# A Mamba layer beside a ternary feed-forward layer on eight cores: signs dealt out by item, the output projection split around the last feed-forward eighth, and two states in one VectorE product

**Profile.** One profiled execution on the slowest core, in us unless ns is written; L12 is line 12 of the kernel. 1 busy time (PEld: TensorE's weight loads), 2 busy tenths in 40 slices (PEclk: granted clock), 3 DMA queues, 4 the chain that ended last, 5 costly groups with the idle time before them and its releaser, 6 DMA issues.

```text
span 5040.9 us, 63454 instructions; the slowest of 8 cores (5009.3 to 5040.9 us)
## 1 busy us (share of the span) xinstructions
PE 4653.6 (92%) x21076; PEld 2086.6 (41%) x21504; DVE 4208.0 (83%) x2437; ACT 3232.4 (64%) x3022; POOL 524.8 (10%) x889
## 2 busy tenths in 40 slices
PE   6989978899998899999999999999999999999999
PEld 3434433344443344444444444444444444444434
DVE  7876468788997899899899999999999999989800
ACT  5655578899996898699689456456446446533311
POOL 1111100000001000100100111110110010011111
PEclk9999989999999999999999999999999999999999
DMA  9877988888668767766866688543453453369976
GB/s 240 198 173 166 224 214 198 209 201 207 217 208 246 224 202 229 241 207 204 254 214 202 216 186 183 160 134 117 138 138 117 134 142 117 130 171 193 186 139 101
DMA packets 317056, 930.11 MB, mean 185 GB/s; under 512 B 47040, under 2 KB 112320, under 8 KB 307008
## 3 DMA queue, kind: packets, MB, share of 16 engines
q0 software_dynamic: 123200, 422.63, 37.6%
q1 hardware_dynamic: 193536, 503.38, 31.9%
HBM read 787.33 MB, written 251.27 MB: 206 GB/s over the span
## 4 chain that ended last, share of the span: by engine, by line
PE 60%; ACT 11%; DMA 11%; issue 9%; DVE 8%; SPq 0%; ACTq 0%; DVEq 0%; POOL 0%; POOLq 0%
PE PG L861 53%; PE PY L911 5%; DVE xb L1071 3%; DMA dnf<-early 3%; DMA guf<-early 3%; ACT early L1252 2%; DMA zsp<-stage 2%; ACT dA L1317 2%; DVE xb L1066 2%; ACT L1269 1%; ACT L1317 1%; ACT early L1296 1%; DMA big<-ygsp 1%; ACT early L1299 1%; ACT small L1269 1%
## 5 line engine op out<-in xcount | busy, mean ns | idle before, releaser
L861 PE MATMUL PG<-big,ring 128*128 128x512 bf16 x17749 | 4077.3, 385 | 202.2 <-ACT small L1269 47.0
L861 PEld LDWEIGHTS PG<-big,ring 128*128 128x128 fp8e4 (+1 forms) x18128 | 1783.7, 99 | 2389.5 <-issue 342.4
L1071 DVE TENSOR_TENSOR_SCAN xb<-dA,xb 128x2048 bf16<-128x2048 f32 x512 | 2263.1, 4420 | 204.2 <-ACT dA L1317 203.2
L1317 ACT ACTIVATE dA<-mid,a_sb 128x2048 f32<-128x2048 bf16 x512 | 1023.2, 2000 | 92.6 <-DVE xb L1071 87.6
L1080 DVE TENSOR_TENSOR xb<-xb,tab 128x2048 bf16<-128x2048 bf16 x512 | 624.0, 1219 | 0.1
L1283 ACT ACTIVATE stage<-PG 128x512 f32<-128x512 f32 (+1 forms) x160 | 108.7, 679 | 739.0 <-PE PG L861 604.9
L911 PE MATMUL PY<-xb,identb 128*128 128x512 bf16 x2010 | 514.8, 382 | 44.1 <-DVE xb L1080 41.6
L1269 ACT ACT_TABLE_LOAD x256 | 328.4, 1283 | 302.4 <-PE PG L861 297.0
L1252 ACT ACTIVATE early<-early 128x1024 fp8e4<-128x1024 f32 x384 | 395.4, 1045 | 186.8 <-DMA guf<-early 102.6
L1066 DVE TENSOR_TENSOR xb<-mid,tab 128x2048 bf16<-128x2048 bf16 x384 | 465.1, 1211 | 6.3 <-DVE mid L1050 6.1
L1317 ACT ACT_TABLE_LOAD x320 | 410.6, 1283 | 59.5 <-DVE xb L1071 54.4
(11 more groups left out here) (83 smaller groups left out, 1730.7 us busy)
## 6 DMA issues: line engine op xcount, KB each, us to landing
early<-wgu SPq DMA_DIRECT2D x256, 512.0 KB, 6.1
ring<-guf POOLq DMA_DIRECT2D x256, 512.0 KB, 5.3
ring<-win POOLq DMA_DIRECT2D x128, 512.0 KB, 8.6
early<-wd SPq DMA_DIRECT2D x128, 512.0 KB, 5.7
ring<-dnf POOLq DMA_DIRECT2D x128, 512.0 KB, 5.8
guf<-early SPq DMA_DIRECT2D x256, 128.0 KB, 6.2
mid<-xsp SPq DMA_DIRECT2D x64, 512.0 KB, 7.3
outT<-stage POOLq DMA_DIRECT2D x128, 256.0 KB, 6.2
```

The source lines that it names most:

```text
L861: mm = e.matmul(out, w[:, o + k * 128:o + (k + 1) * 128], rhs[k], start=(k == 0), stop=(k == len(rhs) - 1))
L1071: e.tensor_tensor_scan(xb[:, g % 4, :], dA[:, g % 2, :], xb[:, g % 4, :], 0.0, ALU.mult, ALU.add).then_inc(S["scan"], 1)
L1317: e.activation(dA[:, g % 2, :], delta[:, i % 2, :], AF.Exp, scale=a_sb[:, i % KDI, s:s + 1]).then_inc(S["exp"], 1)
```

**Timings so far.**

| what | us |
|---|---|
| time before, median of 3 | 5055.91 (5053.67 to 5546.42) |
| profiled execution, its own time | 5042.46 |
| its span (slowest core) | 5040.9 |
| TensorE matmul busy | 4653.6 (92%) |
| VectorE busy | 4208.0 (83%) |
| ScalarE busy | 3232.4 (64%) |

**Computes.**

```python
xn = layernorm(x)                                   # x: [2048, 2048] on each core
# state-space branch (DI = 4096 channels, 16 states)
x, z  = split(xn @ in_proj.T)
x     = silu(causal_conv4(x) + conv_b)
dt, B, C = split(x @ x_proj.T)
delta = softplus(dt @ dt_proj.T + dt_b)             # [2048, 4096]
h_t   = h_{t-1} * exp(delta_t * A) + delta_t * B_t * x_t     # for each channel and state
y_t   = sum_over_states(h_t * C_t) + x_t * D
ssm   = (y * silu(z)) @ out_proj.T
# feed-forward branch (H = 8192), ternary weights
xq    = quantize(rms_norm(xn))
p     = silu(xq @ sign(W_g).T) * (xq @ sign(W_u).T)
out   = x + ssm + p @ sign(W_d).T
```

**Change tried.**

1. Signs: the count due at each slot now follows the item of the slot before: 20/20 = 1 for z, 30/20 for a gate/up item of block 0, 17/20 for one of a later block, 46/20 for a down item of block 0, 54/20 for one of a later block. Before it was 61/64, then 3/2, 2 and 7/5 of a sign per slot.
2. The last feed-forward block stands between the two halves of "oa", and the slots of the moving operand are dealt out to suit.
3. VectorE's product with B for states g and g+1 is one instruction of 128x4096 elements with the other factor broadcast over the pair, and so is the product with C. Both are issued in odd slots; TensorE sums two states at a time, in even slots.

```diff
--- before.py
+++ after.py
@@ -41,9 +41,10 @@
 
 ITEMS = [("x", p, j) for p in range(2) for j in range(KDI)]
 ITEMS += [("z", p, j) for p in (1, 0) for j in range(KDI)]
-for k in range(8):
+for k in range(7):
     ITEMS += ffn(k)
-ITEMS += [("oa", p, m) for p in range(2) for m in range(16)] + [("ob", 0, m) for m in range(16)]
+ITEMS += [("oa", 0, m) for m in range(16)] + ffn(7) + [("oa", 1, m) for m in range(16)]
+ITEMS += [("ob", 0, m) for m in range(16)]
 INDEX = {item: n for n, item in enumerate(ITEMS)}
 N_X = 2 * KDI
 N_TAIL = 16
@@ -215,18 +216,24 @@
     return "dn", (r - 128) // 4, h * 4096 + (r % 4) * 1024
 
 
+def sign_schedule():
+
+    due, d, left = [], EARLY_SIGNS, 0
+    for g in range(SP):
+        kinds = [ITEMS[n] for n in at_slot(g - 1)] if g else []
+        kind, k = (kinds[0][0], kinds[0][1]) if kinds else ("none", 0)
+        left += {"z": 20, "gu": 30 if k == 0 else 17, "dn": 46 if k == 0 else 54, "none": 30}[kind]
+        d, left = min(N_SIGN, d + left // 20), left % 20
+        due.append(d)
+    return due
+
+
+SIGNS_DUE = sign_schedule()
+assert SIGNS_DUE[SP - 4] == N_SIGN
+
+
 def signs_due(g):
-    if g < 0:
-        return EARLY_SIGNS
-    if g < 64:
-        d = EARLY_SIGNS + (g + 1) * 61 // 64
-    elif g < 97:
-        d = EARLY_SIGNS + 61 + (3 * (g - 63)) // 2
-    elif g < 112:
-        d = EARLY_SIGNS + 110 + 2 * (g - 96)
-    else:
-        d = 192 + (7 * (g - 111)) // 5
-    return min(N_SIGN, d)
+    return EARLY_SIGNS if g < 0 else SIGNS_DUE[g]
 
 
 def sign_pieces(g):
@@ -276,7 +283,14 @@
 
 
 
-Q_SLOT = 2
+def q_slot(k):
+    return 1 if k == 7 else 2
+
+
+def p_slots(k):
+    return (2, 0) if k == 7 else (0, 1)
+
+
 X_SLOT = {("x", 0): (0, 1), ("x", 1): (2, 0), ("z", 1): (2, 0), ("z", 0): (1, 0), ("oa", 0): (2, 0), ("oa", 1): (1, 2)}
 
 
@@ -293,12 +307,13 @@
 add_load(1, "xn", 0, SUB_AT[INDEX["z", 1, 8], 1])
 add_load(0, "xn", 1, SUB_AT[INDEX["z", 1, 31], 1])
 add_load(2, "q", 0, SUB_AT[INDEX["z", 1, 31], 0])
-for k in range(1, 8):
+for k in range(1, 7):
     add_load(2, "q", k % 4, DONE[INDEX["gu", k - 1, 31]])
-add_load(2, "yg", 0, DONE[INDEX["gu", 7, 31]])
-add_load(0, "yg", 1, DONE[INDEX["dn", 7, 15]])
-add_load(1, "yg", 2, DONE[INDEX["dn", 7, 15]])
-add_load(2, "yg", 3, SUB_AT[INDEX["oa", 0, 15], 0])
+add_load(2, "yg", 0, DONE[INDEX["gu", 6, 31]])
+add_load(0, "yg", 1, DONE[INDEX["dn", 6, 15]])
+add_load(1, "q", 3, DONE[INDEX["dn", 6, 15]])
+add_load(1, "yg", 2, DONE[INDEX["gu", 7, 31]])
+add_load(2, "yg", 3, DONE[INDEX["dn", 7, 15]])
 add_load(0, "yb", 0, DONE[INDEX["oa", 1, 9]])
 add_load(3, "yb", 1, DONE[INDEX["oa", 1, 11]])
 add_load(1, "yb", 2, SUB_AT[INDEX["oa", 1, 15], 0])
@@ -326,9 +341,10 @@
 NEEDS = {}
 for part, k in ((("x", 1, 0, 0), 0), (("x", 1, 0, 1), 1), (("z", 0, 0, 0), 2), (("z", 0, 0, 1), 3)):
     NEEDS[INDEX[part[:3]], part[3]] = k
-for k in range(8):
+for k in range(7):
     NEEDS[INDEX["gu", k, 0], 0] = 4 + k
-for part, k in ((("oa", 0, 0, 0), 12), (("oa", 0, 0, 1), 13), (("oa", 1, 0, 0), 14), (("oa", 1, 0, 1), 15),
+for part, k in ((("oa", 0, 0, 0), 11), (("oa", 0, 0, 1), 12), (("gu", 7, 0, 0), 13), (("oa", 1, 0, 0), 14),
+                (("oa", 1, 0, 1), 15),
                 (("ob", 0, 0, 0), 16), (("ob", 0, 0, 1), 17), (("ob", 0, 0, 2), 18), (("ob", 0, 0, 3), 19)):
     NEEDS[INDEX[part[:3]], part[3]] = k
 
@@ -485,7 +501,7 @@
             return big[:, 16 * s:16 * s + n, :].rearrange("p a b -> p (a b)")
 
         def p_unit(k, u):
-            return x_slot(u // 16, u % 16)
+            return x_slot(p_slots(k)[u // 16], u % 16)
 
         def stage_of(e):
             if ev_wide(e):
@@ -833,7 +849,7 @@
                 if kind in ("x", "z", "oa"):
                     return [x_slot(X_SLOT[kind, a][s], k) for k in range(16)]
                 if kind == "gu":
-                    return [x_slot(Q_SLOT, k) for k in range(16)]
+                    return [x_slot(q_slot(a), k) for k in range(16)]
                 if kind == "dn":
                     return [p_unit(a, u) for u in range(32)]
                 own = [yb1[:, k, :] if s == 1 else x_slot((0, 3, 1, 2)[s], k) for k in range(15)]
@@ -939,13 +955,15 @@
             for g in range(G + 1):
                 i, q = g // HS, g % HS
                 if g >= 1 and q == 0:
+                    states_sum(g - 2)
                     states_sum(g - 1)
                 if 1 <= q <= 4 and i + 1 < KDI:
                     dt_proj(i + 1, q - 1)
                 for n in at_slot(g):
                     for nn, s in subs_now(n):
                         part(nn, s)
-                if q > 0:
+                if q > 0 and q % 2 == 0:
+                    states_sum(g - 2)
                     states_sum(g - 1)
             for n in range(len(ITEMS) - N_TAIL, len(ITEMS)):
                 for nn, s in subs_now(n):
@@ -1050,8 +1068,9 @@
                 e.tensor_tensor(dxb0, delta[:, i % 2, :], xcl, ALU.mult).then_inc(S["dx"], 1)
 
             def dbx(g):
+
                 p, i, n = g // SP, g // HS, g % HS
-                if i % KDI == 0 and n % 2 == 0:
+                if i % KDI == 0:
                     e.wait_ge(s_bt[n // 2], 16 * (p + 1))
                 if p == 0:
                     e.wait_ge(S["dx"], i + 1)
@@ -1061,9 +1080,10 @@
                     e.wait_ge(S["te"], 64)
                     e.wait_ge(S["xp"], N_X)
                 if g >= 4:
-                    e.wait_ge(S["ns"], g - 3)
+                    e.wait_ge(S["ns"], g - 2)
                 d = dxb0 if p == 0 or i % 2 else dxb1
-                e.tensor_tensor(xb[:, g % 4, :], d, bt[:, n, :], ALU.mult).then_inc(S["dbx"], 1)
+                e.tensor_tensor(xb[:, g % 4:g % 4 + 2, :], d.unsqueeze(1).to_broadcast([128, 2, L]),
+                                bt[:, n:n + 2, :], ALU.mult).then_inc(S["dbx"], 2)
 
             def scan(g):
                 e.wait_ge(S["dbx"], g + 1)
@@ -1072,12 +1092,13 @@
                                      ALU.mult, ALU.add).then_inc(S["scan"], 1)
 
             def h_c(g):
+
                 p, i, n = g // SP, g // HS, g % HS
-                if i % KDI == 0 and n % 2 == 0:
+                if i % KDI == 0:
                     e.wait_ge(s_ct[n // 2], 16 * (p + 1))
-                e.wait_ge(S["scan"], g + 1)
-                x = xb[:, g % 4, :]
-                e.tensor_tensor(x, x, ctab[:, n, :], ALU.mult).then_inc(S["hc"], 1)
+                e.wait_ge(S["scan"], g + 2)
+                x = xb[:, g % 4:g % 4 + 2, :]
+                e.tensor_tensor(x, x, ctab[:, n:n + 2, :], ALU.mult).then_inc(S["hc"], 2)
 
             def gate(i):
                 k = i - KDI
@@ -1155,10 +1176,10 @@
                         p_mul(k)
                 if n == HS - 1 and i + 1 < KDI:
                     dx(i + 1)
-                if g + 1 < G:
-                    dbx(g + 1)
-                if g < G:
-                    h_c(g)
+                if g % 2 == 1:
+                    if g + 1 < G:
+                        dbx(g + 1)
+                    h_c(g - 1)
                 if 2 <= n <= 5 and i + 1 < KDI:
                     delta_sum(i + 1, n - 2)
 
```

**Estimate beforehand.** ScalarE and VectorE were taken to set the first pass's pace, with TensorE nearly always busy in the second. 5056 - 50 (gains) + 110 (third signs) = 5116 us; predicted 5115, 8 in 10 between 5010 and 5180.

**After the run.** Run time went up by 3.5%.

The changed kernel is slower: the ratio of its time to the time before is 1.035, 95% interval 1.021 to 1.050. At 5056 us before, that is about 5233 us, 177 us more. The profiled execution has a span of 5248.3 us on its slowest core (5040.9 before). In many executions one half of the chip, or both, ran at a lower clock and took longer; those are left out.

What follows compares the result with a forecast made beforehand.

Steps and rivals of the forecast that it cites:

- 50 us gained elsewhere: Gate/up slots 30 us, second pass 10 to 15 us, split output projection 5 to 10 us; together about 50 us gained.
- the third sign in a slot: Down slots: some 30 hold three signs; the third waits, ScalarE idles some 5.5 us; 3.5 to 4 us each, about 110.
- pairing narrows how far VectorE may lead TensorE, but over eight slots both still fit: Products for two states: VectorE's possible lead over TensorE shrinks but still suffices over eight slots; no loss put on it.
- The relief of VectorE: VectorE's two products, 1.22 us each, lose the fixed part of every second instruction, put at 0.1 to 0.15 us.
- The gate/up slots: 102 gate/up slots: half a sign less each, plus VectorE's relief, gains 0.3 us a slot, 30 us.
- The split of the output projection: Output projection in two parts, its additions to the output spread out: 5 to 10 us gained.
- The second pass: Second pass, TensorE busy 389 of 400 us: may give 10 to 15 us of its 11 idle us in 400.

**Why the prediction was wrong.**

The forecast was 5115 us with a range from 5010 to 5180: 110 us lost in the down slots, 50 us gained elsewhere. The measured ratio of 1.035 puts the changed kernel at about 5233 us. The kernel got slower, as forecast, but by three times as much. The main cause is the third sign in a slot, which the forecast had; what it missed is the loss by the pairs of states.

- **The main cause was named, and its size was right.** The changed kernel deals out signs at a rate of 2.7 to a down slot of blocks 1 and 2, so that 26 slots of the first pass hold three (some 30 were forecast), and there are two buffers: the third sign stands until the first one's store and the load behind it have landed, and ScalarE's next exponential and so VectorE's scan stand behind it. With the dealing of the signs changed alone the kernel lost 104 us (ratio 1.021), 102 of them in the down slots of blocks 0 to 2, against 110 forecast. That is 4.0 us for each of the 26 slots, where 3.5 to 4 were forecast; and ScalarE idled 5.7 and 6.5 us ahead of the signs in an interval with three of them (blocks 1 and 2), where 5.5 were forecast. In one stretch of 17 such slots, on one core, ScalarE's wait for the signs' transfers grew from 6.7 to 58.9 us, and the scan's wait for the exponential from 9.5 to 53.4 us. With each sign computed twice, but no more of them dealt out, ScalarE did as much work there and the stretches grew by under 7 us. With at most two signs a slot the changed kernel won 77 us back.

- **The step that failed: "pairing narrows how far VectorE may lead TensorE, but over eight slots both still fit".** They don't. With the products with B and C and the sums of the states taken in twos, and nothing else changed, the kernel lost 83 us (5138.05 and 5110.41 us, against 5035.61 to 5049.74). It was to be a small gain, and the step gave no term for a wait between the engines. With pairs, on one core, VectorE waited 136.8 us for TensorE to free a buffer (8.2 before), and TensorE 109.9 us for finished states (43.9 before). The sums in twos alone cost 15 us (not clear of noise), the product with B in pairs alone 26 (the times overlap with those before), the product with C in pairs and the sums in twos 48 (ratio 1.010, 1.007 to 1.013). That the pairs cost these 83 us is shown; by which wait is not. It may be that the two engines do not run at an even pace and that four buffers for single states let one be early when the other was late, but with the sums in twos alone VectorE's wait for buffers rose to 65.6 us for only 15 us of loss, and with both in pairs and C first 25 of the 83 us came back and both waits fell to about 50 us, while 58 us of loss stayed. What carries them is open.

- **The relief of VectorE was mis-sized, too.** The forecast took 0.1 to 0.15 us for every second instruction. By the durations that is so: a pair takes 2284 ns and two single products 2 x 1219 ns, 154 ns less. But consecutive instructions overlap. VectorE's timeline before:

```profile
3445.95 1.22 DVE L1066 TENSOR_TENSOR xb<-early,tab 128x2048 bf16<-128x2048 bf16 x1
3447.08 1.22 DVE L1080 TENSOR_TENSOR xb<-xb,tab 128x2048 bf16<-128x2048 bf16 x1
3448.22 4.42 DVE L1071 TENSOR_TENSOR_SCAN xb<-dA,xb 128x2048 bf16<-128x2048 f32 x1
```

and after:

```profile
3636.06 2.28 DVE L1101 TENSOR_TENSOR xb<-xb,tab 128x4096 bf16<-128x4096 bf16 x1
3638.26 4.42 DVE L1091 TENSOR_TENSOR_SCAN xb<-dA,xb 128x2048 bf16<-128x2048 f32 x1
```

  From start to start a single product takes 1.13 to 1.14 us and a pair 2.20 us: a pair saves some 0.07 us, half to two thirds of what was taken. Over 512 pairs that is about 36 us, and VectorE's busy time in fact fell by 30, from 4208.0 to 4178.3 us. The Trainium skill, page "VectorE: DVE Perf Modes", section "Side-by-side: where the cycles go for N=2048 bf16", gives about 150 cycles of init and decode for an instruction; by its 0.96 GHz that is an estimate of 0.156 us, which agrees with the 154 ns in the durations and not with the 0.07 us that the engine gains from start to start. The measurement decides.

- **The gate/up slots gained nothing.** 0.3 us a slot, 30 us in all, was forecast, because ScalarE had half a sign less there. With the signs dealt out anew and nothing else changed, these slots took 281.5 us where they took 281.9 (block 2), 278.7 for 281.0 (block 1), 284.1 for 276.6 (block 3, where two of the slots hold three signs). ScalarE was the busiest by its tenths, but VectorE was as busy before (91.5 us of 100, ScalarE 92.0, in a stretch of block 1):

```profile
1800.00:1900.00 100.00, 87.75 (x387) 38.89 (x394) 91.50 (x56) 92.00 (x88) 6.88 (x13) 0.95 0.64 190
```

  That VectorE holds the pace there is argued from its busy time; no run shows it, and the pairs, which relieve VectorE, made these slots longer.

- **The split of the output projection was worth nothing.** 5 to 10 us were forecast. The stretch from slot 409 to the end, which holds it, took 1058.6 us, before 1059.4, and the pairs alone moved it by no more than 1.3 us. No kernel had the split alone.

- **The second pass lost.** 10 to 15 us of gain were forecast; slots 254 to 409 took 21 us more, and 20 us more with the pairs alone.

In sum: +104 us from the signs, +83 from the pairs, 0 from the split, and they add up to the +187 us by which the span of the profiled execution grew (the ratio over the executions gives 177). The forecast was 60 us more, from 110 of loss and 50 of gain: of the 127 us between the two sums, 83 are the pairs' loss and 50 the gains that did not come, less 6 by which the signs cost less than forecast.

**What to carry to other kernels.**

Where an engine that works in order must wait for a buffer's round trip, count the round trips a slot may hold, not the work: here two buffers carried two pieces a slot with little loss, and the third stopped everything behind it. Before merging two instructions of a producer into one, ask which buffers it must find free at once and which results its consumer gets later: here 30 us less work for VectorE came with 83 us more time, and with longer waits between two engines that were 93% and 90% busy in the slots before (TensorE and VectorE, 600 to 4700 us of the slowest core). And read an instruction's cost from start to start in the timeline, as the durations in a row can overlap.

**What the runs showed of the hardware.**

TensorE pays twice for a wait: for the time it stands, and for a lower clock behind it. In the changed kernel the granted clock of the 5 us behind an idle of 11.89 us was 0.51 of full speed, that is its level of 1.2 GHz, and 1.00, 2.4 GHz, in the 5 us after that (time, TensorE busy, and further right the granted clock):

```profile
2119.00:2124.00 5.00, 5.00 (x13) 1.78 (x13) 3.38 (x2) 2.52 (x3) 0.00 (x0) 0.51 1.03 370
2124.00:2129.00 5.00, 5.00 (x25) 2.26 (x24) 0.00 (x0) 0.00 (x0) 0.00 (x0) 1.00 1.01 236
```

13 matmuls fell into the first and 25 into the second, and 32 of them took 9.45 us in place of 7.07. The Trainium skill, page "TensorE: Matmul & The Clock Gate", section "Part 1: The HAM clock gate (the "warmup" mystery)", says that the engine's default state is throttled and activity releases it; the trace agrees, with 0.51 behind the idle time and 1.00 in the stretch after it. For the down slots of block 1 the mean granted clock went from 0.97 before to 0.84 in the changed kernel, on one core (1966 to 2100 us before, then 2010 to 2198 us after):

```profile
1966.00:2100.00 134.00, 127.22 (x566) 57.08 (x576) 123.99 (x66) 91.08 (x95) 17.94 (x34) 0.97 0.83 261
2010.00:2198.00 188.00, 134.09 (x551) 57.47 (x561) 119.82 (x46) 107.82 (x112) 16.62 (x31) 0.84 0.78 238
```

TensorE was idle for 54 of these 188 us, so the lower clock can hardly have set the pace there.

A store of 128 KB took 5.9 us from issue to landing and a load of 512 KB 5.2 to 5.8 us (medians of the changed kernel): a quarter of the bytes did not land sooner. How soon a buffer could be used again was set by that trip.
